# Attention projections as three one-pass products of high and low parts, and a new order of the routing constants

**Trace summary.** How to read it: one execution, slowest core, us unless ns; L and a number is a source line. 1 busy time by engine, 2 the same in 40 slices (tenths; PEclk the granted TensorE clock), 3 DMA queues, 4 the chain that set the end, 5 groups by cost and what they waited for, 6 DMA issues and landing times. The chain is left out here.

```text
span 958.3 us, 15051 instructions
## 1 busy us (share of the span) xinstructions
PE 746.7 (78%) x4892; PEld 476.4 (50%) x4892; DVE 544.8 (57%) x1262; ACT 425.9 (44%) x934; POOL 400.1 (42%) x607
## 2 busy tenths in 40 slices
PE   4678889888998898888875858697783399999920
PEld 2243455445554454454542424343773388888820
DVE  4244576667766576666763613636772166666645
ACT  1111364454544454445642544534761266666610
POOL 2312343454353434444331333645777244444410
PEclk9977899999998999999997988978897599999965
DMA  7381655346452555436463008030000123323269
GB/s 246 85 159 34 122 92 96 75 95 119 72 111 73 106 90 101 83 68 117 68 120 146 3 1 261 2 123 33 26 24 25 44 84 95 94 87 97 84 221 332
DMA packets 82356, 93.78 MB, mean 98 GB/s; under 512 B 39087, under 2 KB 71000, under 8 KB 79082
## 3 DMA queue, kind: packets, MB, share of 16 engines
q1 hardware_dynamic: 69482, 76.69, 35.0%
q0 software_dynamic: 5504, 11.54, 3.4%
q10 hardware_dynamic: 7296, 4.59, 1.6%
HBM read 61.73 MB, written 30.67 MB: 96 GB/s over the span
## 5 line engine op out<-in xcount | busy, mean ns | idle before, releaser
L585 ACT ACTIVATE probs_t<-t_b 128x512 f32<-128x512 f32 (+1 forms) x384 | 179.6, 527 | 187.3 <-PE t_b L474 186.7
L659 DVE TENSOR_REDUCE nmax<-s_b 128x1 f32<-128x512 f32 (+3 forms) x512 | 212.9, 477 | 42.5 <-PE s_b L460 42.5
L1383 PE MATMUL ebank<-ew_hi,split 128*128 (+1 forms) x624 | 151.5, 306 | 12.5 <-DVE x L1557 6.4
L456 PE MATMUL s_b<-ks,qs 96*128 96x512 bf16 (+3 forms) x512 | 143.9, 310 | 6.7 <-DVE nmax L659 3.9
L474 PE MATMUL t_b<-qs,ks 99*128 99x512 bf16 (+3 forms) x512 | 132.6, 304 | 12.1 <-DMA qs<-shift_p 10.4
L419 POOL TENSOR_SCALAR_AFFINE_SELECT probs_t<-probs_t 128x384 f32<-128x384 f32 x128 | 66.7, 521 | 178.2 <-ACT probs_t L585 177.4
L498 PE MATMUL ot_b<-probs_t,vh 128*32 128x512 f32 (+3 forms) x1024 | 97.1, 531 | 39.2 <-POOL probs_t L422 22.4
L1383 PEld LDWEIGHTS ebank<-ew_hi,split 128*128 128x128 f32 (+1 forms) x624 | 108.3, 192 | 30.1 <-issue 20.1
L1360 POOL DMA_INDIRECT yr_d<-arena x72 | 69.0, 959 | 98.1 <-DVE arena L1587 96.0
L460 PE MATMUL s_b<-causal,ident_b 128*128 128x128 bf16 x512 | 101.4, 224 | 0.0
L498 PEld LDWEIGHTS ot_b<-probs_t,vh 128*32 128x32 f32 x1024 | 39.1, 127 | 100.3 <-issue 93.8
(11 more groups left out here) (190 smaller groups left out, 1267.7 us busy)
## 6 DMA issues: line engine op xcount, KB each, us to landing
stack_d<-arena SPq DMA_DIRECT2D x16, 768.0 KB, 3.8
qs<-stack_d SPq DMA_DIRECT2D x96, 128.0 KB, 4.4
arena<-yr_d SPq DMA_DIRECT2D x16, 512.0 KB, 10.5
arena<-in_w_dram SPq DMA_DIRECT2D x9, 704.0 KB, 4.4
ks<-stack_d SPq DMA_DIRECT2D x16, 384.0 KB, 7.8
arena<-disp_d SPq DMA_DIRECT2D x36, 128.0 KB, 2.6
arena<-in_x_t_dram SPq DMA_DIRECT2D x8, 512.0 KB, 9.8
ks<-stack_d SPq DMA_DIRECT2D x16, 256.0 KB, 8.6
```

The costliest lines, as they stand in the source:

```text
L456: nc.tensor.matmul(s_b[u][:, at:at + (qt + 1) * P], qs[0:KROWS, ring(g), g % HALF, qt * P:(qt + 1) * P], ks[0:KROWS, ring(g), g % HALF, 0: ...
L585: nc.scalar.activation(probs_t[:, group % 2, g % GH, u * S:u * S + m], t_b[u][:, 0:m], ACT.Exp).then_inc(exp_done, 1)
L659: v.tensor_reduce(nmax[:, g // GH % 2, g % GH * NQ + qt:g % GH * NQ + qt + 1], s_b[u][:, at:at + (qt + 1) * P], AX_X, ALU.max, negate=True ...
L1383: last = nc.tensor.matmul(y_b(n), h(c, m), w[0:m, bass.ds(e, 1), c, :].rearrange("p a n -> p (a n)"), start=c == 0 and i == 0, stop=c == F ...
```

**Timings so far.**

| what | value |
|---|---|
| time, median of 3 runs | 957.93 us (951.26 to 965.64) |
| profiled execution, its own time | 960.13 us |
| its span, mean granted TensorE clock | 958.3 us, 0.892 |
| busy: TensorE, VectorE, ScalarE, GpSimd | 78%, 57%, 44%, 42% |
| 215 to 315 us: TensorE busy, granted clock | 88.96 us, 0.93 |
| L548 (QK) and L555 (V) on TensorE, busy | 70.4 us, 31.1 us |
| idle of TensorE before L498, until GpSimd's L422 | 22.4 us in 7 waits, the longest 3.3 us |
| GpSimd, one tensor_tensor over 128x512 (L405) | 1.04 us |
| idle of VectorE before L1202, until GpSimd's L1110 | 5.97 us |
| idle of VectorE before L1218, until TensorE's L1151 | 15.07 us |
| idle of TensorE before L1140, until GpSimd's L1098 | 5.93 us |

**Reference program.**

```python
def cond(x, conditions, ...):                      # per batch, weights modulated by the condition
    w_down = down_project * (conditions @ down_gamma) + conditions @ down_beta
    w_up = up_project * (conditions @ up_gamma) + conditions @ up_beta
    return relu(x @ w_down) @ w_up + x
def attn(x, gamma, beta, w_qkv):                   # causal, 16 heads of 16
    xn = layernorm(x) * gamma + beta
    q, k, v = split(einsum("bne,fe->bnf", xn, w_qkv), 3)
    return softmax(causal(q * d ** -0.5 @ k.T)) @ v
x = x + attn(cond(x, cond_512, ...), ...)
x = x + ffn(cond2(x, cond_512, W_dec, b_dec, V), ...)
def ffn(x, ...):                                   # 8 experts, 2 of them for each token, and a shared one
    scores = softmax(x @ gate_w.T)
    idx = top_k(scores + gate_b, 2)                # the two experts of a token; weights are their scores
    return sum of the chosen experts' outputs, weighted, + the shared expert's
```

**Change tried.** In attention, the weights and the normalised rows are each kept as a high part in float32r and a low part, the difference. Each product of QK and V becomes three float32r matmuls (high by high, low by high, high by low) in place of one float32 matmul. ScalarE writes xn_hi beside xnt for XT0 and XT1, and GpSimd subtracts to make xn_lo; the weights are split once, at the first XT0, from a load that now lands in the space of probs_t. In routing, GpSimd makes prio and ones ahead of pick, VectorE waits for prio alone before the choice and for the other constants only after the counts, and TensorE's two counts matmuls come after two `reduced` in place of six.

```diff
@@ -180,7 +180,10 @@
     wu = sb("wu", [HID, D])
     gam = sb("gam", [P, KD])
     bet = sb("bet", [P, KD])
-    wqkv = sb("wqkv", [P, KD, 3 * D])
+    wq_hi = sb("wq_hi", [P, KD, 3 * D], F32R)
+    wq_lo = sb("wq_lo", [P, KD, 3 * D], F32R)
+    xn_hi = sb("xn_hi", [P, KD, S], F32R)
+    xn_lo = sb("xn_lo", [P, KD, S], F32R)
     at = [0]
 
     def carve(words):
@@ -209,6 +212,7 @@
     shift_p = sb("shift_p", [GH * NQ, 2, SHIFT, P], BF16)
     shift_r = sb("shift_r", [GH * NQ, 2, P])
     probs_t = sb("probs_t", [P, 2, GH, PACK])
+    wqkv = probs_t[:].rearrange("p a j n -> p (a j n)")[:, 0:KD * 3 * D].rearrange("p (k n) -> p k n", k=KD)
     ot = sb("ot", [P, S])
     rinv = sb("rinv", [P, 2, NQ, GH])
     onorm = sb("onorm", [P, 2, NQ, GH * HD])
@@ -227,6 +231,7 @@
     proj_full, proj_free = sem("proj_full"), sem("proj_free")
     hs_ready, stat_ready, var_ready, eps_added, rstd_ready, xhat_ready = (
         sem(n) for n in ("hs_ready", "stat_ready", "var_ready", "eps_added", "rstd_ready", "xhat_ready"))
+    wq_high, wq_low, xn_high, xn_low = (sem(n) for n in ("wq_high", "wq_low", "xn_high", "xn_low"))
     part1, part2, split_done = sem("part1"), sem("part2"), sem("split_done")
     stack_out = [sem(f"stack_out{i}") for i in range(2)]
     stack_in = [sem(f"stack_in{i}") for i in range(2)]
@@ -398,6 +403,19 @@
                     g.tensor_tensor(var_eps[:], mv[:, :, 1], eps[:], ALU.add).then_inc(eps_added, 1)
                     pool.wait_ge(eps_added, n + 1)
                     g.tensor_tensor(rstd[:], var_eps[:], halfpow[:], ALU.pow).then_inc(rstd_ready, 1)
+                elif name[:2] == "XT":
+
+                    kd = int(name[2])
+                    pool.wait_ge(proj_free, proj(n, name) + 1)
+                    if n == 0 and kd == 0:
+                        pool.wait_ge(wq_high, 1)
+                        g.tensor_tensor(wq_lo[:], wqkv, wq_hi[:], ALU.subtract).then_inc(wq_low, 1)
+                        pool.wait_ge(wq_low, 1)
+
+                    if n > 0:
+                        pool.wait_ge(proj_full, proj(n, name) + 1)
+                    g.tensor_tensor(xn_lo[:, kd, :], xnt[:, kd, :], xn_hi[:, kd, :], ALU.subtract
+                                    ).then_inc(xn_low, 1)
                 elif name[:2] == "QK":
 
                     u = int(name[2])
@@ -514,7 +532,8 @@
 
                 since(pe, proj_free, proj(n, name))
                 if name == "QK0":
-                    pe.wait_ge(wqkv_in, 16)
+                    pe.wait_ge(wq_low, 1)
+                    pe.wait_ge(xn_low, KD * (n + 1))
                 if name == "MD":
                     pe.wait_ge(cond_in, 16)
                     last = nc.tensor.matmul(proj_b[:, 0:2 * HID], condt[:, n:n + 1].broadcast_to([P, P]),
@@ -544,16 +563,18 @@
                 elif name[:2] == "QK":
                     half, which = divmod(int(name[2]), 2)
                     at = which * D + half * P
-                    for kd in range(KD):
-                        last = nc.tensor.matmul(proj_b[:], wqkv[:, kd, at:at + P], xnt[:, kd, :],
-                                                start=kd == 0, stop=kd == KD - 1)
+                    for i, (kd, w, xn) in enumerate((kd, w, xn) for kd in range(KD) for w, xn in (
+                            (wq_hi, xn_hi), (wq_lo, xn_hi), (wq_hi, xn_lo))):
+                        last = nc.tensor.matmul(proj_b[:], w[:, kd, at:at + P], xn[:, kd, :],
+                                                start=i == 0, stop=i == 3 * KD - 1)
                 else:
                     u = int(name[1])
                     for j in range(2):
                         t = 2 * u + j
-                        for kd in range(KD):
-                            last = nc.tensor.matmul(proj_b[:, j * D:(j + 1) * D], xnt[:, kd, t * P:(t + 1) * P],
-                                                    wqkv[:, kd, 2 * D:3 * D], start=kd == 0, stop=kd == KD - 1)
+                        for i, (kd, w, xn) in enumerate((kd, w, xn) for kd in range(KD) for w, xn in (
+                                (wq_hi, xn_hi), (wq_lo, xn_hi), (wq_hi, xn_lo))):
+                            last = nc.tensor.matmul(proj_b[:, j * D:(j + 1) * D], xn[:, kd, t * P:(t + 1) * P],
+                                                    w[:, kd, 2 * D:3 * D], start=i == 0, stop=i == 3 * KD - 1)
                 last.then_inc(proj_full, 1)
 
             for s in STEPS:
@@ -576,6 +597,8 @@
         def _(act):
             def exponentials(g):
                 group = g // GH
+                if g == 0:
+                    act.wait_ge(wq_low, 1)
 
                 if g % GH == 0:
                     since(act, pv_done, group - 1)
@@ -600,8 +623,14 @@
                 elif name[:2] == "XT":
                     kd = int(name[2])
                     act.wait_ge(consts_in, 4 * 16)
+                    since(act, xn_low, KD * n)
+                    nc.scalar.activation(xn_hi[:, kd, :], proj_b[:], ACT.Identity, scale=gam[:, kd:kd + 1],
+                                         bias=bet[:, kd:kd + 1]).then_inc(xn_high, 1)
                     nc.scalar.activation(xnt[:, kd, :], proj_b[:], ACT.Identity, scale=gam[:, kd:kd + 1],
                                          bias=bet[:, kd:kd + 1]).then_inc(proj_free, 1)
+                    if n == 0 and kd == 0:
+                        act.wait_ge(wqkv_in, 16)
+                        nc.scalar.activation(wq_hi[:], wqkv, ACT.Copy).then_inc(wq_high, 1)
                 elif name[:2] == "QK":
                     u = int(name[2])
 
@@ -1086,6 +1115,10 @@
         @block.gpsimd
         def _(pool):
             g = nc.gpsimd
+            for e in range(NE):
+
+                g.memset(prio[:, e:e + 1], float(NE - e)).then_inc(consts_ready, 1)
+            g.memset(ones[:], 1.0).then_inc(made, 1)
             g.memset(pick_f, 0.0).then_inc(pick_ready, 1)
             pool.wait_ge(pick_ready, 1)
             for i, base in enumerate((0, -ZW)):
@@ -1096,12 +1129,8 @@
                             pattern=[[0, NW], [0, G], [1, ZW]], channel_multiplier=0).then_inc(pick_ready, 1)
             pool.wait_ge(pick_ready, 4)
             g.tensor_copy(pick[:].rearrange("p e (g r) -> p e g r", g=G), pick_f).then_inc(pick_ready, 1)
-            for e in range(NE):
-
-                g.memset(prio[:, e:e + 1], float(NE - e)).then_inc(consts_ready, 1)
             g.memset(scan[:], 0.0).then_inc(consts_ready, 1)
             g.memset(bscan[:], 0.0).then_inc(consts_ready, 1)
-            g.memset(ones[:], 1.0).then_inc(made, 1)
             g.iota(blk_n[:], pattern=[[1, NBLK]], base=0, channel_multiplier=0).then_inc(made, 1)
             pool.wait_ge(made, 2)
 
@@ -1141,7 +1170,7 @@
                                      pick[:, k.w_order[n], :], brow[:, cols], start=False, stop=True
                                      ).then_inc(wp_full, 1)
 
-            EARLY = 6
+            EARLY = 2
             for n in range(EARLY):
                 reduced(n)
             pe.wait_ge(chosen_ready, 1)
@@ -1198,7 +1227,7 @@
             link(v.reciprocal(rinv[:], rowsum[:]))
             link(v.tensor_tensor(scores, shifted, over_e(rinv), ALU.mult))
             dve.wait_ge(gateb_in, 16)
-            dve.wait_ge(consts_ready, CONSTS)
+            dve.wait_ge(consts_ready, NE)
             link(v.tensor_tensor(biased, scores, over_t(gateb), ALU.add))
             for j in range(TOPK):
 
@@ -1215,6 +1244,7 @@
                 link(v.tensor_reduce(zr[:, :, j, ZW - 1], work, AX_X, ALU.add))
 
             dve.wait_ge(counted, 2)
+            dve.wait_ge(consts_ready, CONSTS)
             link(v.tensor_copy(scan[:, 0, PAD:, :], total_b[:]))
             cur, shift = 0, 1
             while shift < NT:
```

**Effect.** New time over old: 1.0211, so slower.

| what | before | after |
|---|---|---|
| time, median | 957.1 us | 979.51 us |
| ratio of after to before, 95% interval | | 1.0211 (1.0159 to 1.0262) |
| profiled execution, its own time and span | 960.13, 958.3 us | 982.38, 980.6 us |
| mean granted TensorE clock | 0.892 | 0.867 |
| first weighing of values starts | 115.7 us | 117.3 us |

The account below looks back on a forecast made before the run. TensorE, busy 75 to 91% from 115 to about 515 us, was taken as the bound. 957.9 - 15 + 10 + 3.5 + 0.5 = 957 us, put at 955 for overlapping stalls; range 943 to 967 us.

Parts of the forecast that it names:

- The stall that decided the sign: In attention, the next group's weighing waits for GpSimd's clearing behind XT1's subtraction: 1.7 us for batches 2 to 7, 10 us.
- The gain of the products: QK and V projections: 0.3 us for each of six a batch, 2.0 us a batch, near 15 us over seven.
- The start: Before QK0: second eviction, weight split and subtractions delay about 6 us; three QK return about 0.8 each: 3.5 us later.
- Routing won nothing: In routing, VectorE's slots become earlier but GpSimd's last subtraction, which ended with them, does not, so nothing is won.
- the 0.5 us of the forecast: In routing, GpSimd's last subtraction comes 0.5 us later, as pick does; added to the sum.
- The way to slower that the prediction named: In attention, stalls reach 3.3 us for both XT and ScalarE's extra work delays exponentials: 978 us; slower by over 2%, 0.07.

**Why the prediction was wrong.**

It forecast 955 us, no change, with 943 to 967 us; it was 979.5 us. The stall that decided the sign was named but sized too small, the fall of the clock had no term, and the gain was sized too large.

- **The main cause.** GpSimd's new subtraction for XT1 stands ahead of the clearing of the future keys that TensorE's weighing of the next group waits for. TensorE stood still for 2.44 us there in each of six batches, 14.6 us. With the subtractions for XT0 and XT1 moved behind the clearing of the same step, and every other part of the change kept, the kernel took 956.2 us and not 979.5; with the double eviction and the subtractions put into the kernel before, and no new product, it took 984.5 us against 959.0.
- **The step that failed: the stall was put at 1.7 us a batch, 10 us in all.** It cost 2.7 us a batch. These two views go from the first weighing of a batch to the second, around XT1, both at full clock: first a kernel with attention as before, then the one with the double eviction and the subtractions and nothing else new (columns: stretch, its length, busy time and number of instructions of TensorE, its weight loads, VectorE, ScalarE and GpSimd, the granted clock, the DMA share, GB/s):

```profile
111.90:122.60 10.70, 9.75 (x94) 6.15 (x94) 8.66 (x24) 6.62 (x14) 4.89 (x11) 1.00 0.35 101
378.00:391.40 13.40, 9.71 (x97) 6.26 (x98) 9.62 (x26) 8.46 (x17) 7.32 (x13) 1.00 0.44 103
```

  Three parts were left out, 0.9 us together. The subtraction took 1.26 us, where 1.04 had been taken from an addition of zeros that writes bfloat16. It starts, and the weighing starts, 0.1 us after what releases them. And XT0's second eviction, two steps earlier, already holds TensorE for 0.5 us before the scores by key (3.1 us in six batches). Six times 2.7 is 16 us where 10 were in the sum.
- **The second step that failed: the sum had no term for a fall of the clock.** In the six batch periods the granted clock was 0.94 before and 0.92 after: 0.06 of 365.9 us against 0.08 of 382.3 us, an estimate of about 9 us more lost to half speed. In four of the six new stalls the clock record falls to half as the stall ends. The view of the changed kernel around one, with the weighing starting at 196.78 us:

```profile
193.00:196.70 3.70, 1.35 (x13) 0.79 (x10) 2.01 (x6) 2.87 (x7) 3.29 (x7) 0.99 0.90 153
196.70:200.00 3.30, 3.21 (x20) 1.15 (x24) 0.00 (x0) 0.00 (x0) 0.71 (x2) 0.50 1.08 147
200.00:204.00 4.00, 4.00 (x41) 2.81 (x33) 2.65 (x8) 1.93 (x4) 0.00 (x0) 1.00 0.80 136
```

  TensorE was busy for 1.35 of 3.7 us and then ran at 0.50, which is 1.2 GHz. The Trainium skill, "TensorE: Matmul & The Clock Gate", section "HAM oscillation — how this bites in real kernels", describes this: idle stretches between bunches of matmuls bring the clock down again, and the next bunch starts cold. These rows agree, but not every such stall does it. With the side work alone in the kernel before, the same 2.4 us stalls were followed by half clock in two of six, and the clock of its six batches was 0.96. With the subtractions moved it was 0.94. So how much of the 9 us the stalls bring is not settled; and the execution that shows them, 982.4 us, was at the long end of the four of the changed kernel (972.3 to 982.7 us).
- **The gain of the products, put at 2.0 us a batch, was about 1.5.** At full clock and without a wait, a QK went from 1.78 us in the mean (1.72 to 1.91) to 1.51 (1.46 to 1.59), and a V from 1.74 to 1.53: 0.27 and 0.21 us, where 0.3 had been put down for each of the six. With the products and without the side work on the rows, the six batches took 355.4 us, 10.5 less than the 365.9 before, and the kernel 949.4 us, 0.8% less than the kernel before.
- **The sum over the six batches** is then about -9 for products, +16 for stalls, +9 for the clock, and 382.3 - 365.9 = 16.4 was measured. The other executions bear it out. The last column takes half of the time that the clock record shows at 0.50 off the length; it is an estimate of the length at full clock.

| kernel | six batches | of it at 0.50 | at full clock, estimate |
|---|---|---|---|
| before | 365.9 us | 41.0 us | 345 us |
| attention as before, second execution | 362.3 us | 34.1 us | 345 us |
| new products alone | 355.4 us | 38.5 us | 336 us |
| double eviction and subtractions alone | 379.2 us | 30.7 us | 364 us |
| the change | 382.3 us | 58.9 us | 353 us |
| the change with the subtractions moved | 358.7 us | 43.0 us | 337 us |

  By this column the side work cost 17 us with the new products and 19 without them, and all but about 1 us of it went away when the subtractions moved behind the clearing.
- **The start, put at 3.5 us, stays open.** From the first transpose of the rows (XT0) to QK0 it took 10.2 us where it had taken 3.9, 6.3 us more, and about 6 were forecast. The first weighing came 1.6 us later than before, 117.3 against 115.7; but in the second execution of attention as before it came at 111.9, so these runs do not fix the size.
- **Routing won nothing, as forecast.** VectorE's slots were ready 17 us ahead of GpSimd's last subtraction, and the experts' block starts when both are done. The profile after (slots, last subtraction, first scatter):

```profile
665.36 1.09 DVE L1273 CAST slot_i<-slot_f 128x64 int32<-128x64 f32 x1
...
681.98 1.66 POOL L1149 TENSOR_TENSOR wst<-wfull,wst 64x704 fp32r<-64x704 f32 x1 [1.80 <-ACT wfull L1199]
...
686.75 1.22 POOL L1383 DMA_INDIRECT disp_d<-zr,slot_i  x1 [0.18 <-issue]
```

  Before, they ended within 0.1 us of each other, so making one earlier won nothing. Whether it cost the 0.5 us of the forecast cannot be seen: the stretch took 49.1 and 50.6 us in two executions with the routing of before, 50.8 and 47.3 us in two with the new one.
- **The way to slower that the prediction named**, stalls of 3.3 us for both XT and exponentials delayed by ScalarE's extra work, was put at 978 us with a chance of 0.07. Its mechanism came true in part: one stall of 2.4 us a batch and 0.5 us from the delayed exponentials. That its time nearly met the measured 979.5 us is in part luck, as the clock stood in it no more than in the sum. With the stall already computed on the binding engine, and every omission in that chain making it longer, it deserved far more than 0.07.

**What to carry to other kernels.**

Work given to an engine that is idle half of the time is free only if nothing on the binding engine waits for what stands behind it in the queue. GpSimd was busy for 42% of the kernel, and 1.26 us on it, twice a batch, cost 2.4% of the time against the same work one place further back in the same queue (979.5 and 956.2 us). Even there the side work was not free: without the second eviction and the subtractions for the rows at all, the kernel took 949.4 us. In the profiled executions of these two kernels the six batches differ by 3.3 us and the first weighing by 8.3 us (120.0 and 111.7 us); of the latter, 3.3 us lie between the first transpose and QK0, and the rest stays open, as two executions of the same attention alone differed by 3.8 us in the first weighing. So the whole change, well ordered, won nothing that could be measured against 959.0 us, as the side work took back most of what the products gave. Find, for each step, the instruction that the binding engine waits for, and put new work behind it. When such a stall goes into a sum, take its parts from rows with the same operands and output, add the release times between engines, and give TensorE's clock a range of its own: with the same attention it moved the six batches by 3.6 us between two executions.

**What the runs showed of the hardware.**

- GpSimd goes through its queue in order, as the Trainium skill, "PSUM — Partial Sum Buffer", section "Engine vs sequencer instructions", says ("ScalarE/VectorE/GpSimdE queues are strict FIFO"). The trace agrees: the clearing at 388.47 us, whose exponentials were done before 385.9 us, began only as the subtraction ended.
- GpSimd's subtraction of 128x512 float32 into float32r took 1.26 us; its addition of zeros to the same size, into bfloat16, takes 1.04 us. Both the operands and the output differ, and no run separates them.
- Three float32r products in place of one float32 product saved 12 to 15% of TensorE's time for them: six products of 512 columns took 1.51 us in the mean, about 0.25 us each, and twelve of 256 columns 1.53 us, about 0.13 us each; the float32 forms took 1.78 and 1.74 us.
- The same waits in the same places bring different clocks: six stalls of 2.4 us were followed by half clock in four cases in one kernel and in two in another.
- Two executions with the same attention took 365.9 and 362.3 us for the six batches. With half of the time at 0.50 taken off, they agree within 0.2 us (345.3 and 345.2).
